# Audio tower layer on one core: maxima computed 11 heads ahead, the gate from an exponential, row sends spread over the slots

## The chip, the cores and the metric

One core of one Trainium2 chip. The metric is device time of one execution in microseconds (us), median of several runs; lower is better. Engines: TensorE (PE, its weight loads PEld), VectorE (DVE), ScalarE (ACT), GpSimd (POOL) and the DMA-issuing queue of SyncE (SP).

## The reference

Input x is (8, 375, 128). A time-delay convolution with context 5 gives 371 positions of 256 channels per batch, then ReLU and batch norm. Then causal attention with 16 heads of size 16 on the layer-normed h, and a mixture of experts on the layer-normed result:

```python
h = relu(windows(x) @ W.T + b); h = gamma * (h - mean) * rsqrt(var + eps) + beta   # (8, 371, 256)
q, k, v = split(layernorm(h) @ attn_W + attn_b)          # 16 heads of 16
prob = softmax(where(key <= query, k q / 4, -1e4), keys)
h = h + (prob v) @ out_W + out_b
xf = layernorm(h)
probs = softmax(xf @ gate_w.T); top 4 of 16 experts, weights renormalised
moe = sum_e combine[e] * ((silu(xf @ w1[e].T) * (xf @ w3[e].T)) @ w2[e].T)
shared = (silu(xf @ sw1.T) * (xf @ sw3.T)) @ sw2.T
return h + moe + shared
```

## The kernel before

The order on every engine is written out by hand; semaphores tie the engines together. Work goes batch by batch in ten unrolled steps, s = -2 to 7. In step s an engine interleaves, head by head (h = 0 to 15): **F**, the front of batch s + 2 (convolution at heads 2 to 4, layer norm, transposes at 6 to 8, Q and K projections at 10, 11, 14 and after the heads, V projections at the end); **M**, the softmax maxima of batch s + 1; **X**, exponentials, masking, value products and output projection of batch s; **R**, the routing of batch s - 1.

Q and K are split into three bf16 parts each. The parts (`qkp`) are stored by SP to `qk_scratch` and loaded back as stacks `Qs`, `Ks` with 96 rows (six pairs of parts, 16 channels each), in two halves of eight heads: per half one store and 12 loads (L374 to L381). M makes a head's scores with queries on partitions (L541 to L551), VectorE reduces them (L1094 to L1097), and after eight heads splits the negated maxima into three bf16 parts (L1139 to L1145), TensorE transposes them (L627), ScalarE copies them (L888), and SP sends three rows into `Qs` (L369), where the score product X (L561) adds them as three more rows of its contraction. The maxima of a head stand before, in the step before that of its exponentials, at the same head number. Every queue is in order: SP handles, for each half, first the maxima of the half and then the front's store and loads.

GpSimd masks the exponentials (L1442, L1445) and sends normalised rows of the routed batch by indirect DMA to the experts' regions (`expert_rows`, L1431), one send a head, 12 a batch. `row_i` is overwritten (L1084) only when the sends before have landed.

The feed-forward runs in 132 slots of 128 rows, 24 of the shared expert and 108 of experts, in `ORDER`. A slot is: load rows (SP), transpose (L769), copy (ACT L959), hidden product (L783), silu (ACT L966), multiply (DVE L1298), transpose (L791), copy (DVE L1293), output product (L797), scaling (DVE L1324), and for an expert's slot an indirect send of results (POOL L1516). Eight row buffers (`DEEP`) go round. In the last step, s = 7, slots 0 to 13 stand beside heads 2 to 15, slots up to 23 (`TIGHT` = 24) around the rest of the step with one bank for the hidden product; from 24 on with two banks. The sends of batch 6 follow in GpSimd's queue at the end of step 7 (four, then the inverse deviations, then eight), those of batch 7 with the results of slots 33 to 44, one each. At the end the four results of each row are gathered and added (L1363 to L1530).

ScalarE's Exp and Silu need different tables; each change between them loads one (ACT_TABLE_LOAD).

## Time and profile before

| what | value |
|---|---|
| median of 3 runs | 805.05 us (804.0 to 808.3) |
| profiled execution | 808.25 us, span 806.5 us |
| PE busy | 623.9 us (77%) |
| DVE busy | 517.3 us (64%) |
| POOL busy | 414.9 us (51%) |
| ACT busy | 305.9 us (38%) |
| granted TensorE clock, mean | 0.902 |

The span is one profiled execution, from the first to the last instruction; the profiled execution's own time stands beside it. Busy shares are means over stages that are bound differently. In the rows below a time is a start counted from the span's start, followed by a length; "[x <-y]" is idle time of the engine before the row and what ended it.

### The profile page before, as it was taken

The numbers are of one execution on the slowest core, as the hardware profiler recorded it, in microseconds if no ns is written. First come the engines' busy times: TensorE is split into PE (matmuls) and PEld (weight loads), VectorE is DVE, ScalarE is ACT, GpSimd is POOL, SyncE is SP. The second block draws the span as 40 slices with busy tenths as digits, with TensorE's granted clock in tenths as the row PEclk, the third lists the DMA queues.
The fourth block names the chain that finished last, engine by engine and source line by source line (L and its number), as shares of the span: only waits on it lengthen the run. The fifth ranks groups of instructions, "written<-read, shape, count | busy, mean of one in ns | idle before, by whom it ended". The sixth has DMA issues, their size and how long they took to land.

```text
span 806.5 us, 14272 instructions
## 1 busy us (share of the span) xinstructions
PE 623.9 (77%) x4020; PEld 444.8 (55%) x4020; DVE 517.3 (64%) x1823; ACT 305.9 (38%) x622; POOL 414.9 (51%) x643
## 2 busy tenths in 40 slices
PE   4838499998988979899876777877769999989300
PEld 3425265665656646566553554656557888878200
DVE  3318376596876967769673433455646778867595
ACT  0301236264452633626442799414213444433000
POOL 3303154354956938669381542263566536545475
PEclk9759889999999999999996999998979999999655
DMA  4073742927549275492791521243565535544495
GB/s 147 28 114 39 124 58 58 138 111 126 120 94 160 61 126 122 91 158 68 121 298 70 153 68 53 63 133 99 175 185 148 173 109 159 147 137 123 156 411 208
DMA packets 87660, 103.54 MB, mean 128 GB/s; under 512 B 14200, under 2 KB 77639, under 8 KB 87201
## 3 DMA queue, kind: packets, MB, share of 16 engines
q1 hardware_dynamic: 70833, 73.01, 39.9%
q0 software_dynamic: 11840, 24.98, 9.6%
q10 hardware_dynamic: 4912, 4.65, 2.1%
q8 instruction: 35, 0.57, 0.3%
q14 instruction: 40, 0.33, 0.2%
HBM read 59.57 MB, written 44.63 MB: 129 GB/s over the span
## 4 chain that ended last, share of the span: by engine, by line
PE 36%; POOL 19%; DMA 14%; issue 8%; ACT 7%; DVE 6%; SPq 5%; another core or an unknown queue 3%; POOLq 0%; DVEq 0%; ACTq 0%
PE ex L783 11%; POOL expert_rows L1431 7%; PE pv L797 6%; DMA Ks<-qk_scratch 6%; DMA qk_scratch<-qkp 5%; SPq L381 5%; PE work L591 3%; PE work L769 3%; POOL P L1442 3%; POOL total L1530 3%; POOL P L1445 2%; ACT P L848 2%; PE mx L791 2%; ACT L966 2%
## 5 line engine op out<-in xcount | busy, mean ns | idle before, releaser
L1516 POOL DMA_INDIRECT results<-scaled,place_i x108 | 106.5, 986 | 94.0 <-issue 47.4
L848 ACT ACTIVATE P<-ex 128x742 f32<-128x742 f32 x128 | 100.9, 788 | 78.8 <-PE ex L563 74.7
L783 PE MATMUL ex<-w,rowsT 128*128 (+1 forms) x432 | 117.2, 395 | 8.1 <-ACT rowsT L959 4.5
L1431 POOL DMA_INDIRECT expert_rows<-n,row_i x96 | 101.7, 1059 | 20.5 <-issue 20.2
L1442 POOL TENSOR_SCALAR_AFFINE_SELECT P<-P 128x256 f32<-128x256 f32 x128 | 52.3, 409 | 102.8 <-ACT P L848 102.0
L1094 DVE TENSOR_REDUCE nmax<-mx 128x1 f32<-128x371 f32 x128 | 68.5, 535 | 39.7 <-PE mx L542 38.7
L783 PEld LDWEIGHTS ex<-w,rowsT 128*128 128x128 f32 x432 | 76.4, 197 | 17.7 <-issue 11.3
L1293 DVE COPY hiddenT<-mx 128x128 f32<-128x128 f32 x132 | 38.3, 290 | 73.2 <-PE mx L791 39.9
L797 PE MATMUL pv<-w,hiddenT 128*128 (+1 forms) x264 | 82.9, 397 | 0.2 <-issue 0.2
L959 ACT ACTIVATE rowsT<-work 128x256 f32<-128x256 f32 x132 | 50.7, 384 | 82.8 <-PE work L769 55.2
L591 PE MATMUL work<-convw,xT 128*128 128x256 f32 (+1 forms) x240 | 64.0, 420 | 6.8 <-DVE u L1102 6.4
L541 PE MATMUL mx<-mask_bf,ident_bf 128*128 128x115 bf16 x128 | 29.0, 226 | 47.0 <-DMA Ks<-qk_scratch 29.2
L1464 POOL TENSOR_TENSOR rstd<-mv,neg_half 128x1 f32<-128x1 f32 (+1 forms) x48 | 27.9, 581 | 68.1 <-DVE mv L1168 66.6
L591 PEld LDWEIGHTS work<-convw,xT 128*128 128x128 f32 (+1 forms) x240 | 48.8, 212 | 15.6 <-DVE u L1102 6.8
L1324 DVE TENSOR_SCALAR scaled<-pv,factor 128x256 f32<-128x256 f32 x108 | 52.0, 481 | 7.5 <-PE pv L797 5.7
L966 ACT ACTIVATE silu<-ex 128x128 f32<-128x128 f32 x108 | 29.9, 277 | 67.3 <-PE ex L783 47.2
L769 PE MATMUL work<-ident,rows 128*128 128x128 f32 x264 | 53.0, 284 | 2.4 <-issue 2.0
L1097 DVE TENSOR_REDUCE nmax<-mx 128x1 f32<-128x256 f32 x128 | 52.8, 413 | 0.0
L541 PEld LDWEIGHTS mx<-mask_bf,ident_bf 128*128 128x128 bf16 x128 | 13.2, 103 | 70.2 <-DMA Ks<-qk_scratch 32.7
L575 PE MATMUL pv<-P,V 128*32 128x371 f32 (+2 forms) x768 | 47.8, 382 | 4.7 <-POOL P L1445 4.2
L612 PE MATMUL work<-n1T,wqkv 128*128 128x371 f32 x128 | 47.5, 498 | 0.6 <-ACT n1T L857 0.5
L797 PEld LDWEIGHTS pv<-w,hiddenT 128*128 128x128 f32 x264 | 41.7, 199 | 10.7 <-issue 2.1
(207 smaller groups left out, 1390.5 us busy)
## 6 DMA issues: line engine op xcount, KB each, us to landing
rows<-expert_rows SPq DMA_DIRECT2D x108, 134.5 KB
yc<-results SPq DMA_DIRECT2D x24, 512.0 KB, 11.2
qk_scratch<-qkp SPq DMA_DIRECT2D x16, 556.5 KB, 5.1
Qs<-qk_scratch SPq DMA_DIRECT2D x96, 92.8 KB, 3.7
Ks<-qk_scratch SPq DMA_DIRECT2D x96, 92.8 KB, 5.5
w<-w_in SPq DMA_DIRECT2D x3, 2176.0 KB
expert_rows<-n SPq DMA_DIRECT2D x24, 128.0 KB
rows<-expert_rows SPq DMA_DIRECT2D x24, 128.0 KB
```

Source lines behind the costliest of these rows:

```text
L591: mm = pe.matmul(w[0:ROWS[t], 0:D], xT[:, 128 * t + c:128 * t + c + ROWS[t]], convw[:, c, :], start=(c == 0), stop=(c == CONTEXT - 1))
L769: mm = pe.transpose(rowT_place(j)[:, 128 * c:128 * (c + 1)], rows[:, u, 128 * c:128 * (c + 1)], ident[:])
L783: mm = pe.matmul(hid_place(j), rowsT[:, j % 2, 128 * c:128 * (c + 1)], w13[:, c, bass.ds(expert[n], 1), :].rearrange("p a h -> p (a h)") i ...
L797: pe.matmul(y_place(j), hiddenT[:, j % 2, :], w2[:, bass.ds(expert[n], 1), :].rearrange("p a d -> p (a d)") if kind == "expert" else w2[:, ...
L848: nc.scalar.activation(P[:, h % 8, :, :], ex[:, :, 0:T], ACT.Exp).then_inc(exp_done, 1)
L959: nc.scalar.activation(rowsT[:, j % 2, :], rowT_place(j), ACT.Copy).then_inc(rowT_copied, 1)
L1094: nc.vector.tensor_reduce(nmax[:, 2, h:h + 1], mx[:, 0, 0:T], AX.X, ALU.max, negate=True).then_inc(mxa_done, 1)
L1097: nc.vector.tensor_reduce(nmax[:, 1, h:h + 1], mx[:, 1, 128:384], AX.X, ALU.max, negate=True).then_inc(mxb_done, 1)
L1324: nc.vector.tensor_scalar(scaled[:, j % DEEP, :], y_place(j), factor[:, j % DEEP, 0:1], None, ALU.mult).then_inc(y_scaled, 1)
L1431: nc.gpsimd.indirect_dma_start(out=expert_rows, out_offset=bass.IndirectOffsetOnAxis(ap=row_i[0:ROWS[t], n:n + 1], axis=0), in_=n2[0:ROWS[ ...
L1442: nc.gpsimd.affine_select(out=blocks, in_=blocks, pattern=[[0, 2], [1, 128]], compare_op=ALU.is_ge, fill=0.0, base=0, channel_multiplier=-1)
L1516: nc.gpsimd.indirect_dma_start(out=results, out_offset=bass.IndirectOffsetOnAxis(ap=place_i[:, u:u + 1], axis=0), in_=scaled[:, u, :], in_ ...
```

## The change

- **Maxima ahead.** The maxima of a head are made 11 heads before its exponentials (`LEAD`), so heads 11 to 15 of batch s stand beside heads 0 to 4 of step s, and heads 0 to 10 of batch s + 1 beside heads 5 to 15. Splits are at heads 5 and 13, transposes and copies at 6 and 14. SP sends the second half first in a step, the first half behind the front's first half (in step -1 behind both halves).
- **Stacks.** The Q and K weights are put in the order (channel, head) by ScalarE into `wqk`, so that a stack row of eight heads is one run of 6,144 bytes (`TP` = 384 columns); nine loads a half.
- **Prologue.** `vec` is loaded before `wqkv`; the scaling moves to ScalarE; V is cleared at head 9 of step -2; the bias is folded after the projections; step -1 has 11 heads of maxima from head 9 on.
- **Gate.** In slots below `TIGHT` ScalarE computes exp(-x), and VectorE 1/(1 + exp(-x)) * x * y in four operations.
- **Slots.** Slots beside heads start at head 6 (10 of them), `TIGHT` is 20; the last six shared slots stand among the experts'; of batch 6's sends eight stand ahead of the inverse deviations; batch 7's sends go with every second slot from 30 on.

```diff
+Q_RUNS = [(3, 0, 0), (2, 1, 3 * HS), (1, 2, 5 * HS)]
+K_RUNS = [(3, 0), (2, 3 * HS), (1, 5 * HS)]
+FIRST_BESIDE = 6
+AFTER_HEADS = H - FIRST_BESIDE
+TIGHT = AFTER_HEADS + 10
+SENDS_AT = LAST_ROUTE + 9
+ORDER = [("shared", n) for n in range(BESIDE)] + [("expert", n) for n in range(EARLY + LATE)]
+for n in range(BESIDE, SHARED):
+    ORDER.insert(SENDS_AT + 6 + 4 * (n - BESIDE), ("shared", n))
-TIGHT = 24
+LEAD = 11
+FIRST_MAXIMA = H + NT + 1 - LEAD
...
-            for dst, src in ((wqkv, wqkv_d), (qkb, qkb_d)):
-                sp.dma_start(dst[:], src).then_inc(const_in, 16)
             sp.dma_start(vec[:].rearrange("p a d -> p (a d)"), vec_d.partition_broadcast(128)).then_inc(vec_in, 16)
+            sp.dma_start(wqkv[:], wqkv_d).then_inc(wqkv_in, 16)
+            for d in range(HS):
+                sp.dma_start(qkb[HH * d:HH * (d + 1)], qkb_d[bass.ds(d, HH, step=HS)]).then_inc(wqkv_in, 16)
...
+                if X:
+                    send_maxima(s, 1)
+                if M and not F:
+                    send_maxima(m, 0)
+                for half in range(2):
+                    if F:
+                        wait_apart(sp, parts_ready, 4 * f + 2 * half + 2)
+                        wait_apart(sp, stack_in[half], 16 * LOADS * f)
+                        sp.dma_start(qk_scratch[half].rearrange("q a p t -> p q a t"),
+                                     qkp[:, :, :, half, :]).then_inc(qk_stored[half], 16)
+                        if X:
+                            wait_apart(sp, ex_ready, H * s + (half + 1) * HH)
+                        wait_apart(sp, qk_stored[half], 16 * (f + 1))
+                        for copies, part, row in Q_RUNS:
+                            for c in range(copies):
+                                sp.dma_start(stack_rows(Qs[p], row + HS * c, HS, half),
+                                             scratch_rows(half, 0, part, 1)).then_inc(stack_in[half], 16)
+                        for parts, row in K_RUNS:
+                            sp.dma_start(stack_rows(Ks[p], row, HS * parts, half),
+                                         scratch_rows(half, 1, 0, parts)).then_inc(stack_in[half], 16)
+                    if M and F and half == (0 if X else 1):
+                        send_maxima(m, 0)
...
-                    if M:
-                        maxima_scores_a(h)
                     if X:
                         exp_scores(h)
-                    if M:
-                        maxima_scores_b(h)
+                        if ahead(s, h)[0] < B:
+                            maxima_scores(*ahead(s, h))
+                    if s == -1 and h >= FIRST_MAXIMA:
+                        maxima_scores(0, h - FIRST_MAXIMA)
-                    if M and h == 9:
-                        transpose_maxima(0)
+                    if X and h == H - LEAD + 1:
+                        transpose_maxima(s, 1)
+                    if X and M and h == H - LEAD + HH + 1:
+                        transpose_maxima(m, 0)
-                    if beside and h >= 2:
-                        slot(h - 2)
+                    if beside and h >= FIRST_BESIDE:
+                        slot(h - FIRST_BESIDE)
...
+                if j < TIGHT:
+                    nc.scalar.activation(silu[:, j % 2, :], hid_place(j)[:, 0:HID], ACT.Exp, scale=-1.0).then_inc(silu_ready, 1)
+                else:
+                    nc.scalar.activation(silu[:, j % 2, :], hid_place(j)[:, 0:HID], ACT.Silu).then_inc(silu_ready, 1)
...
+                nc.vector.tensor_scalar(silu[:, j % 2, :], silu[:, j % 2, :], 1.0, None, ALU.add).then_inc(gate_chain, 1)
+                dve.wait_ge(gate_chain, 3 * j + 1)
+                nc.vector.reciprocal(silu[:, j % 2, :], silu[:, j % 2, :]).then_inc(gate_chain, 1)
+                dve.wait_ge(gate_chain, 3 * j + 2)
+                nc.vector.tensor_tensor(silu[:, j % 2, :], silu[:, j % 2, :], hid_place(j)[:, 0:HID],
+                                        ALU.mult).then_inc(gate_chain, 1)
+                dve.wait_ge(gate_chain, 3 * j + 3)
                 nc.vector.tensor_tensor(hidden[:, j % 2, :], silu[:, j % 2, :], hid_place(j)[:, HID:2 * HID],
                                         ALU.mult).then_inc(hidden_ready, 1)
...
-                    for n in range(TOPK):
+                    for n in range(2 * TOPK):
                         send(n2s[1 - p], n, late_sent)
...
-                if first_send <= j < first_send + NT * TOPK:
-                    send(n2s[1], j - first_send, late_sent)
+                if j >= SENDS_AT and (j - SENDS_AT) % 2 == 0 and (j - SENDS_AT) // 2 < NT * TOPK:
+                    send(n2s[1], (j - SENDS_AT) // 2, late_sent)
```

## Rows read from the trace of the kernel before

**Rows 1.** The page, costliest groups: line engine op, tiles xcount | busy, mean | idle.

```profile
L541 PE MATMUL mx<-mask_bf,ident_bf 128*128 128x115 bf16 x128 | 29.0, 226 | 47.0 <-DMA Ks<-qk_scratch 29.2
```

**Rows 2.** Timeline of the first 40 us: start, length, engine, line, what [idle before, releaser].

```profile
13.10 0.43 DVE L996 TENSOR_SCALAR wqkv<-wqkv 128x512 f32<-128x512 f32 x1 [9.78 <-DMA gate<-gate_in]
...
16.79 1.34 DVE L1009 MEMSET V<- 128x1536 f32 x1 [0.27 <-issue]
...
18.72 4.61 PE L591 MATMUL work<-convw,xT 128*115 128x256 f32 x10 [6.38 <-DVE u L1102]
```

**Rows 3.** Timelines of TensorE and GpSimd at the starts of steps.

```profile
52.89 0.28 PE L541 MATMUL mx<-mask_bf,ident_bf 128*128 128x115 bf16 x1 [13.06 <-DMA Ks<-qk_scratch]
...
56.66 1.91 PE L591 MATMUL work<-convw,xT 128*128 128x256 f32 x4
...
80.50 1.64 POOL L1470 TENSOR_TENSOR qkp<-r,qkp 128x371 bf16<-128x371 f32 x2 [9.73 <-ACT qkp L872]
...
99.28 0.28 PE L541 MATMUL mx<-mask_bf,ident_bf 128*128 128x115 bf16 x1 [7.34 <-DMA Ks<-qk_scratch]
...
398.12 0.23 PE L541 MATMUL mx<-mask_bf,ident_bf 128*128 128x115 bf16 x1 [1.28 <-DMA Ks<-qk_scratch]
```

**Rows 4.** Timeline of TensorE at the end of a full step.

```profile
394.51 2.32 PE L619 MATMUL work<-wqkv,n1T 128*128 128x256 f32 x8
```

**Rows 5.** Timelines of the last step and of the slots.

```profile
444.61 0.32 PE L561 MATMUL ex<-Qs,Ks 99*128 99x371 bf16 x1
...
514.40 1.03 PE L783 MATMUL mx<-w,rowsT 128*128 128x256 f32 x4
...
515.79 0.28 DVE L1298 TENSOR_TENSOR hidden<-silu,mx 128x128 f32<-128x128 f32 x1
...
532.19 1.03 PE L783 MATMUL ex<-w,rowsT 128*128 x4
...
751.09 1.24 PE L797 MATMUL pv<-w,hiddenT 128*128 x4
```

**Rows 6.** Timeline of ScalarE inside a head of the last step.

```profile
481.40 1.28 ACT L966 ACT_TABLE_LOAD   x1
...
482.99 1.28 ACT L848 ACT_TABLE_LOAD   x1
```

**Rows 7.** Hidden products (L783, four a slot) by stretch; columns: stretch, length, PE, PEld.

```profile
532.00:548.00 16.00, 4.09 (x12) 2.54 (x12) 0.82 0.52 158
...
573.00:604.00 31.00, 11.70 (x36) 7.11 (x36) 0.83 0.63 194
...
620.00:720.00 100.00, 61.64 (x240) 40.71 (x239) 1.00 0.50 146
```

**Rows 8.** Timeline of SP's DMA issues in a full step.

```profile
386.76 2.71 SPq L381 DMA_DIRECT2D Qs<-qk_scratch  x6
```

**Rows 9.** The page, DMA issues: what, xcount, KB each, us from issue to landing.

```profile
qk_scratch<-qkp SPq DMA_DIRECT2D x16, 556.5 KB, 5.1
...
vec<-vec_in SPq DMA_DIRECT2D x1, 768.0 KB, 7.9
...
cols<-cols_in SPq DMA_DIRECT2D x1, 2.0 KB, 2.4
```

**Rows 10.** Timeline of TensorE, the score product of head 5.

```profile
407.65 0.32 PE L561 MATMUL ex<-Qs,Ks 99*128 99x371 bf16 x1
```

**Rows 11.** Timeline of a full step at heads 8 and 9.

```profile
368.90 0.32 PE L561 MATMUL ex<-Qs,Ks 99*128 99x371 bf16 x1
...
372.48 0.34 PE L627 MATMUL work<-ident_bf,nm_parts 128*24 128x128 bf16 x3
...
373.57 2.01 SPq L369 DMA_DIRECT2D Qs<-nmT  x3
```

**Rows 12.** Groups of VectorE by line: busy, mean ns of one.

```profile
L1152 DVE RECIPROCAL rden<-work 128x12 f32<-128x12 f32 x32 | 7.1, 223 | 3.8 <-PE work L583 3.6
...
L1059 DVE RECIPROCAL esum<-esum 128x3 f32<-128x3 f32 x8 | 1.4, 176 | 0.3
```

**Rows 13.** Timeline of GpSimd, results, from the first on.

```profile
539.36 1.03 POOL L1516 DMA_INDIRECT results<-scaled,place_i  x1 [0.31 <-issue]
...
543.29 0.98 POOL L1516 DMA_INDIRECT results<-scaled,place_i  x1 [0.30 <-issue]
544.58 0.98 POOL L1516 DMA_INDIRECT results<-scaled,place_i  x1 [0.30 <-issue]
```

More of the change, by code:

```diff
@@ L23 @@
 K_PART = [0, 1, 2, 0, 1, 0]
+Q_RUNS = [(3, 0, 0), (2, 1, 3 * HS), (1, 2, 5 * HS)]
+K_RUNS = [(3, 0), (2, 3 * HS), (1, 5 * HS)]
+LOADS = sum(copies for copies, _, _ in Q_RUNS) + len(K_RUNS)
 SROWS = HS * len(Q_PART)
@@ L88, in work_plan @@
     for s in range(-2, B):
-        n = sum(stages(s)[stage] for _, _, stage in WORK) % 2
-        for name, k, stage in WORK:
+        units = FIRST_WORK if s < 0 else WORK
+        n = sum(stages(s)[stage] for _, _, stage in units) % 2
+        for name, k, stage in units:
             if stages(s)[stage]:
@@ L398, in _, with send_maxima @@
-            steps(sp, step)
+            def send_maxima(b, half):
+                sp.wait_ge(evac["mt"], 2 * b + half + 1)
+                for i in range(PARTS):
+                    sp.dma_start(Qs[b % 2][SROWS + i:SROWS + i + 1, half * HH:(half + 1) * HH, 0:T],
+                                 nmT[i * HH:(i + 1) * HH, 0:T]).then_inc(nmax_in[half], 16)
             slot_regs = [sp.alloc_register(f"row{u}") for u in range(DEEP)]
             region_regs = [sp.alloc_register(f"region{e}") for e in range(E)]
-            sp.wait_ge(pad_sent, 16)
@@ L423, in pad_region @@
+            steps(sp, step)
             def pad_region(e):
@@ L810, in _ @@
             steps(pe, step)
-            for j in range(H + 2 + NT, SLOTS):
+            for j in range(AFTER_HEADS + 4 + NT, SLOTS):
                 slot(j)
@@ L904, in step @@
                                           ones_bf[0:H * NT, :]).then_inc(ones_in, 16)
+                if F and not M:
+                    act.wait_ge(wqkv_in, 16 * (1 + HS))
+                    for c in range(KC):
+                        for qk in range(2):
+                            nc.scalar.activation(wqk[:, c, qk, :].rearrange("p (a d h) -> p a d h", a=2, d=HS),
+                                                 wqkv[:, c, qk, :].rearrange("p (a h d) -> p a d h", a=2, d=HS), ACT.Copy,
+                                                 scale=1.0 if qk else HS ** -0.5)
+                    nc.scalar.activation(qkb[:, 0, :], qkb[:, 0, :], ACT.Copy, scale=HS ** -0.5).then_inc(prep, 1)
                 beside = s == B - 1
@@ L1217, in step @@
                         residue(2)
-                    if beside and h >= 2:
-                        slot(h - 2)
+                    if beside and h >= FIRST_BESIDE:
+                        slot(h - FIRST_BESIDE)
                 if F:
                     residue(3)
-                if M:
-                    split_maxima(1)
+                if F and not M:
+                    dve.wait_ge(fold_ready, 1)
+                    nc.vector.tensor_tensor(out_b, out_b, pv[:, 0, 0:D], ALU.add).then_inc(bias_ready, 1)
+                if s == -1:
+                    for h in range(H - FIRST_MAXIMA, LEAD):
+                        maxima(0, h)
+                        if h == HH - 1:
+                            split_maxima(0, 0)
                 if beside:
-                    slot(H - 2)
-                    slot(H - 1)
+                    slot(AFTER_HEADS)
+                    slot(AFTER_HEADS + 1)
                 if X:
```

255 lines of the change are left out of this document (131 added, 124 removed).

## The prediction

> **What bounds the kernel now.** I read the chain that ended last first. It has no single owner: matrix products, GpSimd's row sends and the DMAs of the Q and K stacks take turns in it. So a gain has to be looked for stage by stage, and the span falls into four stages; for each I took the timeline of the engine that the waits name.
>
> The first is the prologue, up to the first exponential at 99.3 us. TensorE stands 6.4 us behind VectorE, which clears V before it evacuates the first convolution [rows 2]; then 13.1 us and 7.3 us behind the K stack [rows 3]. The second is the seven attention steps, to 444.6 us, where the product that waits is again the first maxima product of a step: 29.2 us in all behind Ks [rows 1], of which 20.4 us are those two, so 8.8 us are left for the later steps. The third is the last attention step with the first feed-forward slots beside it: 87.6 us from its first score product to the hidden product of slot 24 [rows 5]. Here ScalarE changes its table twice a head, at 1.28 us each: once for the silu line, once for the exponentials' [rows 6]. The fourth is slots 24 to 131: 219 us for 108 slots (532.19 to 751.1 [rows 5]), while the undisturbed stretch does 60 slots in 100 us or better [rows 7]. After it come 55 us of gathering and adding, which the change does not touch.
>
> **Part 1: prologue.** V is cleared after the norms, not ahead of the first evacuation; `vec` is asked for before `wqkv`; the scaling of the weights goes to ScalarE. VectorE now begins at 13.1 us, held until the last constant has landed, and evacuates only after the last clearing, at 18.3. I estimate its start at 8 to 9 us (vec is then the third transfer, issued at 1.7 us, and took 7.9 us as the fifth [rows 9]) and its first evacuation at 9.7 us: 8.6 us off. The 16 small qkb transfers cost SP 16 x 0.45 = 7.2 us [issue cost as in rows 8] and delay wo and gate, which nobody needs before the biases are folded. The weights are needed at about 20 us, the copies end near 15; that cover gone, each microsecond counts fully. The two V memsets (1.34 us each) lie in the 3 us in which VectorE waits for the first Q/K products; nothing is charged.
>
> In step -1 the convolution of batch 1 stood behind the 13.1 us wait and three heads of maxima (52.9 to 56.7) [rows 3]; the maxima now start at head 9. So the last split of its first half moves from 80.50 + 1.65 = 82.15 us to 82.15 - 8.6 - 13.1 - 3.8 = 56.6 us. But the maxima of batch 0 are now sent by SP behind both halves of batch 1. A store takes 5.1 us to land [rows 9]; six loads take 2.71 us to issue [rows 8], so nine take 4.1. Chain: 56.6 + 5.1 + 4.1 + 5.1 + 4.1 = 75.0, the last of three maxima transfers is issued 2 x 0.67 = 1.3 later and lands after 2.4: 78.7. First exponential 78.7 in place of 99.3: **-20.5 us**, bounds -14 and -26 by how much of the folding and the interleaved maxima falls on it.
>
> **Part 2: maxima 11 heads ahead.** The stack of the next batch is now needed at head 5, not at head 0. From 394.51 + 2.32 = 396.8 us, the end of a step, the stack was 1.3 us late [rows 3, 4]; five heads are 9.5 us even in the shortest step (398.12 to 407.65) [rows 3, 10], so the wait goes: -8.8 us over the later steps. The same products and reductions stay. Each stack transfer reads and writes runs of 6 KB where it had 742 bytes; off the path now, so worth nothing.
>
> What is late next is the second half of the maxima. Heads 11 to 15 are done beside heads 0 to 4, split at head 5, transposed at head 6, and needed by the score product of head 8. Before, that path had a whole half step. Its cost: transposes at 372.48, SP begins at 373.57, so 1.1 us; two more issues of 0.67; then a small transfer from issue to landing, 2.4 us [rows 9, 11]: 1.1 + 1.3 + 2.4 = 4.8 us. On TensorE, from the transposes behind head 6 to the product of head 8 there is one head with a transpose, about 2.2 us in a full step (368.90 is head 8 [rows 11]). That leaves a stall of 2.0 to 2.6 us in each of the six full steps, 13 us, and 1 us in step 6, which stands behind GpSimd later anyway. GpSimd is nearly level with TensorE at heads 8 to 12, so the stall also delays its masks and isn't won back. Sum of part 2: -8.8 + 14 = **+5 us**; bounds -9 (a stall wholly covered) and +15.
>
> The first half is split at head 13 and sent behind the nine loads of the first half stack. In rows: 386.76 + 4.1 + 1.3 + 2.4 = 394.6, against 396.8. It is in time by 2.2 us.
>
> A rule bears on this. The 2.4 us row is of a transfer of 2 KB from HBM. The Trainium skill (DMA: Bandwidth & Descriptors, Anatomy of one DMA) gives a fixed cost of about 2.0 us whatever the size, for the GpSimd path. By it the path is 4.4 us, the stalls 10 us in place of 14, and the sum 4 us lower.
>
> **Part 3: the last step.** Heads 0 to 5 carry five maxima and no slot: 9.5 us to head 5 [rows 10], one more head and the table's waits, 13 us. Then come ten heads with slots 0 to 9 and ten tight slots, 10 to 19, all of which share one hidden bank: the next hidden product waits until the gate has read the last. The loop is now 1.39 from product to multiply (514.40 to 515.79), the multiply's 0.28 [rows 5] and 0.15 back = 1.8 us. The change adds an addition (0.20, between the small operations of rows 12 and that multiply), a reciprocal, a multiply (0.28), and three semaphore gaps of 0.04. The reciprocal of 128 elements stands nowhere. Lower bound: any 128x128 operation, 0.28. But 3 elements take 176 ns and 12 take 223 [rows 12], 5.2 ns for each more element, so 128 take 0.176 + 125 x 0.0052 = 0.83 us, or 1.05 if the PSUM source hides some. I take 0.90: a loop of 3.3 us. VectorE's own work in a slot is then 2.9 us, under it.
>
> So 13 + 10 x 3.3 + 1 for two value products + 10 x 3.3 + 3.5 for the three residual slots = 83.5 us to slot 20, and 4 slots at 1.63 (100 us over 60, less the few records that are missing) [rows 7] to slot 24: 90. Before: 87.6. **+3 us**, although the table loads are gone, because fewer slots lie beside the heads and each has grown. With the cheap reciprocal the loop is 2.7 and the term -9.
>
> The Trainium skill (VectorE: DVE Perf Modes, First, the fixed hardware budget) says that the reciprocal is an iterative divide with a repeat count of 8. Taken as 8 cycles an element, at the 0.96 GHz it gives, 128 elements would be 1.07 us, an estimate: the term would be +6. The two rows agree with it roughly.
>
> **Part 4: the sends.** 108 slots at 1.63 are 176 us, so 43 of the 219 us are lost. GpSimd's first result leaves only at 539.36, behind eight sends that follow the last norms; the eight row buffers fill, and three slots take 16 us: 11 lost. Between 573 and 604 it does a send and a result for each slot, 2.6 us, and 9 slots take 31 us: 16 lost [rows 7]. Now four sends remain behind the norms, and a send comes at every second slot: 2 x 1.29 + 1.3 = 3.9 us [rows 13] for two slots of 3.26. The lag of 0.6 x 12 = 7.7 us fits nearly in the ring. I give back 9 of the 11 and 5 of the 16: **-14 us**; bounds 0 and -22, since in these stretches ScalarE and VectorE also wait for something the trace can't name.
>
> Sum: -20.5 + 5 + 3 - 14 = -26.5 us. The profiled execution took 808.25 us, 0.4% over the median of 805.05; from the median, **778.5 us**.
>
> **Rivals.** (a) The stall at head 8 is covered, or the reciprocal costs what a multiply does: -14 or -12, so 764 to 766, both 752. For it: the masks lag anyway; against it: the two rows of the reciprocal and the 4.8 us. 0.27. (b) Spreading the sends gives nothing back, since the unnamed waits come with the sends and paddings themselves, whose number stays: +14, 792. 0.15. (c) Slower than before: the first half of the maxima, which SP sends behind a store and nine loads, comes late for head 0 of each of seven steps. It has 2.2 us in hand; to eat 26.5 us it must slip by 2.2 + 3.8 = 6 us, which long runs into single partitions could do; with 8 us, 819 us. Nothing in the rows shows it. 0.04. (d) The tables are loaded all the same, twice a head: 10 x 2.56 = 26 us, and the change is worth nothing: 804. Against it: the copies between load and load need none. 0.02. My forecast, 770 to 786: 0.52.
>
> The range is 756 to 798: it takes in most of (a) and (b). Within 0.5% (4 us) of before is about what a measurement of this kernel can't tell from no change. Faster 0.93, same 0.04, slower 0.03.
>
> **What would show it.** First exponential near 79 us; no wait of a maxima product for Ks; a wait of about 2 us before the score product of head 8 in steps 0 to 5, behind the maxima's transfer; a DVE reciprocal of 0.8 to 1.05 us and silu-line activations 3.3 us apart in the tight slots; no table load between heads; the first result near slot 20 and 14 us less for slots 24 to 131. I am wrong if head 8 doesn't wait, if the reciprocal is under 0.5 us, or if the tail of unnamed waits stays whole.

## The result, and the profile after

| | median of 10 runs | span of the profiled execution | mean granted clock |
|---|---|---|---|
| before | 806.19 us (803.25 to 814.02) | 806.5 us | 0.902 |
| after | 865.76 us (860.03 to 869.36) | 863.8 us | 0.867 |

The ratio is 1.0725, 95% interval 1.0683 to 1.0766: 60 us slower, where 26.5 us less was forecast. The stages of the two profiled executions, in us, cut at the first score product of steps 0, 6 and 7 and at ScalarE's gate activations of slots 24 and 131:

| stage | before | after | difference | forecast |
|---|---|---|---|---|
| start to first score product | 99.7 | 81.7 | -18.0 | -20.5 |
| six full steps (0 to 5) | 298.7 | 376.6 | **+77.9** | +4 |
| step 6 | 46.3 | 46.8 | +0.5 | +1 |
| step 7 to slot 24 | 92.3 | 104.4 | +12.1 | +3 |
| slots 24 to 131 | 213.3 | 197.6 | -15.7 | -14 |
| rest | 56.3 | 56.7 | +0.4 | 0 |

The prediction cut the last step at the hidden product of slot 24, before at 532.19 and now at 608.41 us: by that cut the last step grew by 15.7 us and the slots behind it lost 19.3.

So one stage turned the sign. First the waits of TensorE in the whole changed kernel (engine, line, what released it: us in total, times, longest); here L604 is the score product, L626 the transposes of a value group, L634 the convolution, L832 the hidden product:

```profile
PE ex L604 <- DMA Qs<-nmT: 31.5, 8, 12.8
PE mx L832 <- DVE hidden L1383: 18.0, 16, 2.0
PE work L626 <- DVE next_row L1127: 16.5, 7, 3.0
PE work L634 <- DMA xT<-xT_in: 15.3, 6, 3.8
```

The waits for the K stack [rows 1] are gone, as intended. The hidden products belong to the last step. The other three also reach into the six full steps, but not whole: 11.9 of the 31.5 us for the maxima lie there (12.8 are in the prologue and 6.9 in step 6), 13.2 of the 16.5 at L626 and 11.5 of the 15.3 for the block. The next two views, kernel before and kernel after, give the six full steps (from:to, length, busy time of PE, PEld, DVE, ACT, POOL with instructions, granted clock as a share of 2.4 GHz, DMA share, GB/s):

```profile
99.66:147.95 48.29, 43.78 (x326) 29.03 (x324) 33.71 (x101) 21.87 (x38) 21.36 (x48) 0.94 0.49 71
147.95:196.26 48.31, 45.21 (x353) 30.89 (x351) 36.94 (x126) 22.98 (x41) 21.62 (x48) 0.96 0.60 123
196.26:246.82 50.56, 44.32 (x354) 29.74 (x352) 38.58 (x127) 22.91 (x41) 34.56 (x60) 1.00 0.59 112
246.82:298.24 51.42, 45.63 (x353) 30.63 (x351) 38.40 (x126) 22.91 (x41) 34.48 (x60) 0.97 0.61 114
298.24:348.45 50.21, 45.62 (x352) 30.62 (x351) 38.41 (x126) 22.91 (x41) 34.46 (x60) 0.97 0.56 110
348.45:398.34 49.89, 44.32 (x353) 29.68 (x351) 38.37 (x126) 22.91 (x41) 34.48 (x60) 1.00 0.62 115
```

```profile
81.65:137.22 55.57, 48.34 (x324) 30.67 (x325) 33.14 (x99) 21.74 (x37) 20.83 (x48) 0.85 0.20 49
137.22:199.06 61.84, 50.94 (x353) 33.80 (x352) 36.90 (x127) 23.03 (x41) 21.42 (x49) 0.86 0.39 102
199.06:265.99 66.93, 54.58 (x352) 35.80 (x351) 38.43 (x127) 23.06 (x41) 34.54 (x61) 0.80 0.37 88
265.99:328.83 62.84, 50.61 (x353) 33.35 (x352) 37.82 (x127) 22.84 (x41) 34.47 (x61) 0.86 0.39 93
328.83:395.79 66.96, 54.33 (x352) 35.48 (x351) 38.43 (x127) 23.06 (x41) 34.34 (x61) 0.80 0.36 87
395.79:458.27 62.48, 51.14 (x352) 33.64 (x351) 37.83 (x127) 23.03 (x41) 34.47 (x61) 0.86 0.38 93
```

TensorE executes the same instructions (324 to 326 in the first step, 352 to 354 in the others), yet is busy 309.9 us in place of 268.9. The clock accounts for these 41 us: it falls to between 0.80 and 0.86, and busy time multiplied by the mean clock, 0.84 and 0.97, is about 260 us in both kernels. The other 37 us are new idle time. VectorE, ScalarE and GpSimd did the same work in the same time, and the DMA share fell.

Where in a step? Between successive score products, step 2 before (196.26) and after (199.06) differ at three places: head 2 (3.8 us, then 8.6), heads 6 to 8 (6.2, then 12.2), heads 13 and 14 (4.1, then 10.1). The first is the convolution, which waits for its input block `xT`. The timelines of the changed kernel at head 2 show it (start, length, engine, line, what, and in brackets the idle time before it with its releaser; rows of SP, ScalarE's queue and TensorE):

```profile
191.51 0.38 SPq L437 DMA_DIRECT2D qk_scratch<-qkp  x1
194.78 3.53 SPq L444 DMA_DIRECT2D Qs<-qk_scratch  x6
198.36 1.35 SPq L447 DMA_DIRECT2D Ks<-qk_scratch  x3
199.26 0.36 ACTq L946 DMA_DIRECT2D xT<-xT_in  x1
205.45 4.60 PE L634 MATMUL work<-convw,xT 128*128 128x256 f32 x10 [2.57 <-DMA xT<-xT_in]
211.36 2.32 PE L634 MATMUL work<-convw,xT 128*128 128x256 f32 x10
```

And the same in the kernel before:

```profile
192.85 0.39 SPq L374 DMA_DIRECT2D qk_scratch<-qkp  x1
199.74 2.71 SPq L381 DMA_DIRECT2D Qs<-qk_scratch  x6
199.99 2.40 PE L591 MATMUL work<-convw,xT 128*128 128x256 f32 x10 [0.23 <-DMA xT<-xT_in]
```

Before, the loads of the second half stack went out 6.9 us after the store; now they go out 3.3 us after it, and so ahead of the transfer of the next input block, which lands 6.2 us after it was asked for. In the kernel before it was asked for at 195.52 and its convolution began at 199.99, 4.5 us later and with a wait of 0.23 us: it was only just in time there. That the loads start sooner fits the page's row of the store in the changed kernel, 3.2 us to landing where [rows 9] have 5.1:

```profile
qk_scratch<-qkp SPq DMA_DIRECT2D x16, 576.0 KB, 3.2
```

TensorE stands 2.57 us, and then the convolution takes 4.60 us in place of 2.40. The clock in stretches of 2 us in the changed kernel (columns as above):

```profile
202.00:204.00 2.00, 0.88 (x8) 0.50 (x7) 1.40 (x5) 0.79 (x1) 1.79 (x4) 0.95 0.93 193
204.00:206.00 2.00, 0.55 (x1) 0.50 (x2) 0.00 (x0) 0.00 (x0) 1.80 (x4) 0.50 1.10 292
206.00:208.00 2.00, 2.00 (x6) 1.64 (x5) 0.00 (x0) 0.00 (x0) 0.38 (x1) 0.50 0.33 103
208.00:210.00 2.00, 2.00 (x6) 1.45 (x6) 0.00 (x0) 0.00 (x0) 0.00 (x0) 0.50 0.00 0
210.00:212.00 2.00, 2.00 (x15) 1.72 (x14) 1.56 (x5) 1.16 (x2) 0.86 (x2) 0.84 0.00 0
```

The granted clock falls to 1.2 GHz (0.50) while TensorE stands, and stays there for some 5 us of uninterrupted work after the wait ended at 205.45. The waits at head 13 (of step 1, two rows) and at heads 6 to 8 (of step 2, three rows), TensorE's timeline:

```profile
181.39 0.55 PE L626 MATMUL work<-ident,oT_raw 128*128 128x128 f32 x3 [1.90 <-DVE next_row L1127]
183.58 2.84 PE L654 MATMUL work<-n1T,wqk 128*128 128x371 f32 x4 [0.56 <-ACT nmT L937]
223.11 0.44 PE L642 MATMUL work<-ident,n 128*128 128x128 f32 x2 [1.04 <-DVE o L1217]
224.27 0.50 PE L669 MATMUL work<-ident_bf,nm_parts 128*24 128x128 bf16 x3 [0.72 <-DVE logit L1079]
228.59 0.49 PE L604 MATMUL ex<-Qs,Ks 99*128 99x371 bf16 x1 [1.72 <-DMA Qs<-nmT]
```

The last is the stall at head 8 that was forecast, close to its size (1.7 to 2.5 us, where 2.0 to 2.6 stood). The four rows above it were not forecast: TensorE waits for the engine that has to empty one of the two work banks. At head 13 this comes from the list that gives out the banks, which was changed too, as the run bank_order shows (the projection of the second row takes 2.84 us; at the full clock it takes 1.41). At heads 6 to 8 the bank of the third row has the same neighbour in the list as before; what is new is that VectorE splits the maxima there (218.93 to 220.48) ahead of the operation waited for. No run separates these causes.

### The profile page after: what moved, and what is told of

Read it like the earlier page. It is cut to its first block and busy times, and to the rows that moved or that the text cites. A ratio compares the mean times of both kernels' runs of the same rounds, so it can differ in the third digit from the quotient of the medians.

```text
span 863.8 us, 14278 instructions
## 1 busy us (share of the span) xinstructions
PE 652.9 (76%) x4020; PEld 460.8 (53%) x4020; DVE 543.9 (63%) x1880; ACT 276.4 (32%) x601; POOL 412.8 (48%) x643
## 5 line engine op out<-in xcount | busy, mean ns | idle before, releaser
L897 ACT ACTIVATE P<-ex 128x742 f32<-128x742 f32 x128 | 100.8, 787 | 101.5 <-PE ex L606 95.7
L832 PE MATMUL ex<-w,rowsT 128*128 (+1 forms) x448 | 117.6, 385 | 6.0 <-ACT rowsT L1021 3.3
L1516 POOL DMA_INDIRECT expert_rows<-n,row_i x96 | 102.2, 1065 | 20.5 <-issue 20.5
L832 PEld LDWEIGHTS ex<-w,rowsT 128*128 128x128 f32 x448 | 77.0, 192 | 14.6 <-issue 5.4
L634 PE MATMUL work<-convw,xT 128*128 128x256 f32 (+1 forms) x240 | 69.4, 449 | 15.3 <-DMA xT<-xT_in 15.3
L846 PE MATMUL pv<-w,hiddenT 128*128 (+1 forms) x264 | 80.6, 388 | 0.2 <-DVE resid L1407 0.2
L604 PE MATMUL ex<-Qs,Ks 99*128 99x371 bf16 x128 | 47.3, 369 | 37.6 <-DMA Qs<-nmT 31.5
L634 PEld LDWEIGHTS work<-convw,xT 128*128 128x128 f32 (+1 forms) x240 | 52.5, 226 | 26.3 <-issue 16.7
L654 PE MATMUL work<-n1T,wqk 128*128 128x371 f32 x128 | 57.4, 584 | 3.9 <-ACT nmT L937 3.4
L618 PE MATMUL pv<-P,V 128*32 128x371 f32 (+2 forms) x768 | 53.9, 420 | 2.3 <-POOL P L1530 2.3
L589 PE MATMUL mx<-Ks,Qs 96*128 96x371 bf16 x128 | 46.5, 363 | 0.0
L1165 DVE TENSOR_TENSOR u<-work,vec 128x256 f32<-128x256 f32 (+1 forms) x24 | 10.2, 424 | 57.3 <-PE work L634 57.3
## 6 DMA issues: line engine op xcount, KB each, us to landing
yc<-results SPq DMA_DIRECT2D x24, 512.0 KB, 10.8
```

The costliest lines, as they stand in the source:

```text
L618: mm = pe.matmul(pv[32 * j:32 * j + VW, values_bank(s, g), q0:T], V[p][:, kt, h, :], probs, start=(kt == 0), stop=(kt == NT - 1))
L634: mm = pe.matmul(w[0:ROWS[t], 0:D], xT[:, 128 * t + c:128 * t + c + ROWS[t]], convw[:, c, :], start=(c == 0), stop=(c == CONTEXT - 1))
L654: mm = pe.matmul(w[:, 0:T], wqk[:, c, qk, 128 * half:128 * (half + 1)], n1T[:, c, 0:T], start=(c == 0), stop=(c == KC - 1))
L832: mm = pe.matmul(hid_place(j), rowsT[:, j % 2, 128 * c:128 * (c + 1)], w13[:, c, bass.ds(expert[n], 1), :].rearrange("p a h -> p (a h)") i ...
L846: pe.matmul(y_place(j), hiddenT[:, j % 2, :], w2[:, bass.ds(expert[n], 1), :].rearrange("p a d -> p (a d)") if kind == "expert" else w2[:, ...
L897: nc.scalar.activation(P[:, h % 8, :, :], ex[:, :, 0:T], ACT.Exp).then_inc(exp_done, 1)
```

## The experiments

Theory A: a late operand costs TensorE twice, the wait and then a stretch at 1.2 GHz; what made operands late are the block `xT`, the order of banks and the maxima. Theory B: only the waits count. Theory C: another engine sets the steps. "Before" is the kernel before, measured on the same chip beside each run; its medians were 804.63, 806.66, 809.37 and 804.23 us. "Less than the change" compares a median with the change's 865.76 us; as the medians of the kernel before differ by 5 us among themselves, such a difference is good to some 5 us.

| run | median us | ratio to before (95%) |
|---|---|---|
| early_x | 834.55 | 1.0358 (1.0274 to 1.0442) |
| bank_order | 849.67 | 1.0556 (1.0469 to 1.0642) |
| filler | 853.39 | 1.0597 (1.0508 to 1.0686) |
| silu_back | 855.26 | 1.0612 (1.0512 to 1.0712) |
| lead13 | 815.64 | 1.0108 (1.0073 to 1.0144) |
| lead13_x | 796.78 | 0.9885 (0.9821 to 0.9949) |
| lead13_x_silu | 791.35 | 0.9780 (0.9723 to 0.9837) |
| before_sends | 807.18 | 0.9993 (0.9955 to 1.0032) |
| before_late_x | 807.35 | 1.0009 (0.9951 to 1.0066) |
| before_gate | 812.43 | 1.0033 (0.9982 to 1.0085) |
| sends_back | 865.43 | 1.0766 (1.0694 to 1.0837) |
| lead13_sends_first | 772.60 | **0.9595** (0.9518 to 0.9671) |
| before_later_x | 840.54 | 1.0446 (1.0359 to 1.0533) |
| stack_after_x | 834.79 | 1.0370 (1.0288 to 1.0453) |
| filler_heads | 853.70 | 1.0581 (1.0439 to 1.0722) |

**early_x**

```diff
-                if F:
+                if F and s <= 0:
                     # the load of batch f
...
+                    if X and F and f + 1 < B and h == 8:
+                        load_x(f + 1)
```

> The change with one edit: the input block xT of the next batch is asked for at head 8 of the step before, instead of at the step's start (five of the six full steps; the first stays). Theory A (a product that arrives at a wait loses twice: the wait, and then TensorE runs at half the granted clock): the waits for xT (15.3 us in six steps, 13 of them in these five) go, and with them the slow convolution (4.6 us in place of 2.4), 4.8 us a step, 24 us in all: about 842 us, ratio to the kernel before 1.045. Theory B (the wait alone is lost): 13 us, 853 us. Theory C (nothing of the step is set by xT, GpSimd or VectorE follow right behind): 863 to 866 us.

Measured 31 us less than the change. Head 2 of steps 1 to 5, which took 7.1 to 8.8 us, now takes 3.3; the six steps together fell from 376.6 to 346.3. Theory A, and more than it asked for; C, which asked for 863 us or more, is out. (The waits in these five steps were 11.5 us; the expectation's 15.3 counts one of 3.8 us in the prologue.)

**bank_order**

```diff
...
-("rk", 0, "R"), ("mt", 0, "M"), ("onorm", 2, "E"), ("qk", 2, "F"),
+("rk", 0, "R"), ("onorm", 2, "E"), ("mt", 0, "M"), ("qk", 2, "F"),
...
```

> The change with one edit: in the list that gives out the two work banks, the transposes of the first half of the maxima stand behind the transposes of the third group of values, as the instructions do, not ahead. The third group then no longer waits until VectorE has read the ranks. Theory A (wait and slow clock): the 16.5 us of waits at head 13 and about as much slow clock go, less about 1 us a step because the transposes of the maxima now wait for the ranks: 838 to 845 us. Theory B (the wait alone): about 855. Theory C: the wait only moves to the transposes of the maxima one head later, 863 to 866 us.

16 us less: head 13, 3.3 to 4.7 us in steps 1 to 5, now takes 1.4, some 14 us in all. Another 6 us went at head 2 of steps 1 and 2 (8.0 and 8.6 us, now 4.6 and 5.9), and other heads gave some back. The median lies between A and B, since part of the wait moves on: the waits of maxima products for VectorE rose from 5.3 to 10.8 us.

**filler**

```diff
                     w = bank("conv", t)
+                    if t == 0 and X:
+                        for _ in range(6):
+                            pe.matmul(w[:, 0:D], ident[:], convw[:, 0, :], start=True, stop=True)
                     if t == 0:
                         pe.wait_ge(x_in, 16 * (f + 1))
```

> The change with six extra matrix products (2.3 us at the full clock) into the convolution's own bank ahead of its wait for xT, in each of the six full steps; they are overwritten. Theory A (TensorE's clock falls because it stood still): the convolution runs at the full clock, 2.4 us in place of 4.6, and what follows too; 2 to 3 us a step, 12 to 18 us in all, so 848 to 854 us although there is more work. Theory B (being late is all, the clock falls for another reason): 865 to 869 us.

12 us less with more work: each of its four runs (851.4 to 856.3 us) is under the lowest of the change (860.0). The granted clock in step 2 of this run, over the same place, and then TensorE's timeline with the filler and the convolution:

```profile
203.50:205.50 2.00, 2.00 (x11) 1.77 (x10) 0.00 (x0) 0.00 (x0) 1.81 (x4) 1.00 0.67 216
205.50:207.50 2.00, 2.00 (x13) 1.74 (x12) 0.19 (x1) 0.00 (x0) 0.54 (x1) 1.00 0.22 69
```

```profile
202.36 2.75 PE L633 MATMUL work<-convw,ident 128*128 128x256 f32 x12
204.95 2.32 PE L637 MATMUL work<-convw,xT 128*128 128x256 f32 x10
```

The clock stays at 1.00 and the convolution takes 2.32 us. Nothing was done to the block's transfer; only the standstill is gone. That rules out B, which asked for 865 to 869 us.

**silu_back** (Silu for all slots; no exponential, addition, reciprocal, extra multiply)

```diff
-                if j < TIGHT:
-                    nc.scalar.activation(silu..., hid_place(j)[:, 0:HID], ACT.Exp, scale=-1.0)
...
-                if j >= TIGHT:
+                if True:
                     # one multiply by the second half
```

> The change with Silu on ScalarE for every slot, without the exponential, the addition, the reciprocal and the extra multiply; slots, sends and the attention steps stay as changed. By the prediction's terms the tight slots 10 to 19 take 1.8 us in place of 3.45 (-16 us) and the ten heads with a slot get 2.56 us of table loads back, of which VectorE's 1.4 us less work takes a part (+3 to +8): 853 to 861 us. Rival: the loop of a head with a slot is bound by the scores and not by the gate, then the loads cost their whole 2.56 us in ten heads and it ends at 870 us or over.

10.5 us less by the medians, but the intervals of the two ratios overlap (1.0512 to 1.0712 and 1.0683 to 1.0766); from step 7's first score product to slot 20 the profile has 90.7 us in place of 96.8. The table loads came back, 1.28 us twice a head, and most heads with a slot then take 3.9 to 4.3 us; with the exponential 3.4 to 3.9. The tight slots go the other way: most are 2.5 us apart or less, against 3.45. So in this pair of profiles the gate cost about 6 us; what its heads gained was less than what the tight slots lost.

**lead13**

```diff
-LEAD = 11
+LEAD = 13
...
-         ("onorm", 0, "E"), ("lg", 0, "R"), ("n1t", 0, "F"), ("mt", 1, "E"), ("n1t", 1, "F"),
+         ("mt", 1, "E"), ("onorm", 0, "E"), ("lg", 0, "R"), ("n1t", 0, "F"), ("n1t", 1, "F"),
...
-         ("qk", 1, "F"), ("rk", 0, "R"), ("mt", 0, "M"), ("onorm", 2, "E"),
+         ("qk", 1, "F"), ("mt", 0, "M"), ("rk", 0, "R"), ("onorm", 2, "E"),
...
+                        if h - FIRST_MAXIMA == HH - 1:
+                            split_maxima(0, 0)
```

> The change with the maxima 13 heads ahead in place of 11, and the two work banks given out in the order of the instructions (the transposes of the maxima stand ahead of the value groups at heads 4 and 12). The second half of the maxima is then sent two heads earlier. Theory A (the stall of 1.7 to 2.5 us at head 8 with the two short waits ahead of it puts TensorE on the slow clock; heads 6 to 8 take 11.9 us where they took 6.3 before the change): the 5.6 us of each full step go, 34 us, and the 16 us of the bank order: about 818 us. Theory B (only the measured wait for the maxima, 12 us in six steps, and the waits at head 13 go): about 838. Theory C (the stall moves: the stack is now needed at head 3 and is late there, or VectorE's chain is late everywhere): 850 us, what the bank order alone gave.

50 us less than the change; steps 0 to 5 took 313.5 us. Heads 6 to 8 fell from 12.2 to 6.3 us in step 2, and the wait at head 8 is gone in all six full steps.

**lead13_x** (the edits of lead13 and early_x)

> The same, with the input block asked for at head 8 of the step before. Theory A: another 31 us, as that edit gave alone: about 787 us, a step near 49 us. Rival: the steps are then bound by GpSimd or by the K stack and give back less than half of it: 802 us or over.

19 us less than lead13, not 31: in two of the five steps the block had hardly been late any more (head 2 took 4.0 and 4.1 us). Each of the last three full steps now takes 50.2 us and the six 298.8, what they took in the kernel before (298.7). TensorE stands idle in them 29.6 us, against 29.8: the 8.2 us for the K stack are gone, and short waits of under 1 us each, for ScalarE, VectorE and GpSimd, have taken their place. So even with the new stalls mended, taking away the wait for the K stack gained nothing in the six steps. What sets their length now was not tested.

**lead13_x_silu**

> The same, with Silu in every slot in place of the exponential, addition, reciprocal and two multiplies. Taken alone that gave 10.5 us, and the last step does not depend on the steps before it: about 776 us, under the kernel before. Rival: 787, if the gate's gain came only through the slower clock.

5.4 us less than lead13_x, half of silu_back's 10.5 and close to the 6.1 of its profile; in this pair of profiles the stretch to slot 20 takes 90.3 us in place of 95.7. Both expected times started from 787 us, which lead13_x missed by 10; as gains, 10.5 us or none, the result lies between them. The intervals of the two ratios just overlap.

**before_sends**

```diff
...
+ORDER = [("shared", n) for n in range(BESIDE)] + [("expert", n) for n in range(EARLY + LATE)]
+for n in range(BESIDE, SHARED):
+    ORDER.insert(SENDS_AT + 6 + 4 * (n - BESIDE), ("shared", n))
...
-                    for n in range(TOPK):
+                    for n in range(2 * TOPK):
...
-                if first_send <= j < first_send + NT * TOPK:
+                if j >= SENDS_AT and (j - SENDS_AT) % 2 == 0 and (j - SENDS_AT) // 2 < NT * TOPK:
```

> The kernel before with the sends and the shared slots spread as in the change and nothing else (last step, gate, maxima and prologue as before). The prediction's part 4 gives 14 us: 792 us, ratio 0.983. After the change slots 24 to 131 took about 19 us less than before, of which a part may come from elsewhere. Rival (b) of the prediction, the unnamed waits stay: 804 to 806 us.

No gain. Slots 24 to 48 fell from 71.6 to 61.2 us, but 48 to 72 rose from 41.9 to 47.5, 72 to 131 by 2.7 and the last step to slot 24 by 2.6: the ten microseconds went back elsewhere.

**before_late_x** (the load behind head 0's exponential)

> The kernel before with one edit: in the six full steps ScalarE asks for the next input block behind its first exponential and not at the start of the step, some 3 us later; no work is added. The block lands about 5.9 us after it is asked for, so the convolution should wait some 3 us a step, which it never did in the kernel before. Theory A (wait and then a slow clock): 3 us of waiting and 2 to 3 us more at 1.2 GHz in each of six steps, 30 to 36 us: 837 to 843 us. Theory B (the wait alone): 18 us, 825 us. Theory C (GpSimd or VectorE set the step and swallow it): 806 to 812 us.

A miss of the experiment: nothing became late. Asked for at 244.35 us, the block was there at 247.62, 3.3 us later, while the stack's loads began only at 246.89. So it tells nothing of the clock, but it shows that the block can land in 3.3 us; after it came before_later_x and stack_after_x.

**before_gate** (the exponential gate in the 24 slots of the kernel before)

> The kernel before with the exponential gate in its 24 slots beside the last step and nothing else. The two table loads of each head (2 x 1.28 us) go, the tight loop of slots 14 to 23 grows from about 1.9 to 3.45 us. Theory from the run with Silu put back (the gate cost 6 to 10 us there): 812 to 817 us. The prediction's own terms: fourteen heads with a slot save up to 2 us each, ten tight slots lose 1.5: 806 minus 28 plus 15, so 793 us at best.

The ratio, 1.0033 with an interval of 0.9982 to 1.0085, is -1.5 to +7 us: within the noise, at the edge of the first theory and far from the 13 us less of the prediction's terms.

**sends_back** (the change, with the sends and shared slots as before)

> The change with the sends and the shared slots of the kernel before (eight sends behind the last norms, twelve in consecutive slots, shared slots together), all else as changed. If the 16 us that slots 24 to 131 gained come from spreading: 880 us. If they come from the longer last step, in which GpSimd works off its queue, as the kernel before with spread sends (no gain) suggests: 864 to 870 us.

Nothing lost that the noise would show: the ratio is 1.0766 where the change has 1.0725, and the intervals overlap. With before_sends (0.9955 to 1.0032) this shows, from both sides, that the spreading is not worth the 14 us forecast. In the profile slots 24 to 131 take 206.0 us, 8.4 more than in the change, and the last step to slot 24 takes 100.4, 4.0 less.

**lead13_sends_first** (lead13_x_silu with SP's order changed)

```diff
+                if X:
+                    send_maxima(s, 1)
                 if s == B - 2:
                     # the waits for, and loads of, w13
...
-                if X:
-                    send_maxima(s, 1)
...
+                        if s == -1 and half == 1:
+                            send_maxima(m, 0)
                         wait_apart(sp, qk_stored[half], 16 * (f + 1))
...
-                    if M and F and half == (0 if X else 1):
+                    if M and F and X and half == 0:
                         send_maxima(m, 0)
```

> The kernel with 13 heads of lead, the early input block and Silu, with SP's order mended at two places: in step -1 the first half of batch 0's maxima goes out between the store and the nine loads of the second half stack, and in step 6 the maxima go out ahead of the 2 MB of expert weights. The first score product waited 13 us for maxima whose three transfers SP issued 10 us after they were ready, the one of head 8 in step 6 waited 7.3 us. Theory A: the first exponential comes near 72 us in place of 82.8 and step 6 is 7 to 8 us shorter: 791 less 18, 773 us. Rival: the second half of the K stack, not the maxima, is late next: 784 to 791 us.

773 us were expected, 772.6 measured. The first score product comes at 74.4 us in place of 82.8 in lead13_x_silu, and step 6 is 8 us shorter than there (41.3 in place of 49.6). In the change, the maxima of the prologue are ready at 67.0 and issued only at 75.84 us. Those of step 6 are ready at 471.5 and issued at once, at 471.54, but free head 8 only at 478.97: the expert weights were asked for at 459.70, and the DMA engines are 99% busy from 470 to 476. Rows of the change (the copy of the maxima, SP, the first score product):

```profile
66.53 0.47 ACT L937 ACTIVATE nmT<-work 24x371 bf16<-24x371 bf16 x1
71.78 2.62 SPq L444 DMA_DIRECT2D Qs<-qk_scratch  x6
75.84 2.12 SPq L390 DMA_DIRECT2D Qs<-nmT  x3
81.65 0.49 PE L604 MATMUL ex<-Qs,Ks 99*128 99x371 bf16 x1 [12.79 <-DMA Qs<-nmT]
```

And of this run:

```profile
68.67 2.12 SPq L390 DMA_DIRECT2D Qs<-nmT  x3
73.58 3.27 SPq L446 DMA_DIRECT2D Qs<-qk_scratch  x6
74.43 0.49 PE L606 MATMUL ex<-Qs,Ks 99*128 99x371 bf16 x1 [4.34 <-DMA Qs<-nmT]
```

**before_later_x** (the load behind head 2's exponential)

> The kernel before; in the six full steps the next input block is asked for behind the third exponential (head 2), with no work added. Asked for behind the first exponential it still landed in time, because it takes only about 3 us. Now it is asked for when the convolution would begin, so TensorE should stand 3 to 4 us in each of six steps. Theory A (a slow clock follows the wait): 20 us of waits and 2 to 3 us a step at 1.2 GHz on top, 36 us: 843 us, and the granted clock of a step falls from 0.97 to near 0.85. Theory B (the wait alone): 20 us, 827 us, and the clock stays.

840.5 us, near A's 843 and 12 over B's 827 to 829 (its own base of 804.2 and the 24.4 us of waits). In this otherwise unchanged kernel, TensorE's waits for the block sum to 24.4 us in six steps, the six steps take 330.2 us in place of 298.7 and TensorE is busy 277.1 in place of 268.9. The timeline and the windows at one of the places:

```profile
265.40 0.33 ACTq L897 DMA_DIRECT2D xT<-xT_in  x1
269.53 4.20 PE L591 MATMUL work<-convw,xT 128*128 128x256 f32 x10 [3.89 <-DMA xT<-xT_in]
```

```profile
268.00:270.00 2.00, 0.47 (x1) 0.50 (x2) 0.00 (x0) 0.00 (x0) 0.98 (x1) 0.50 1.17 188
270.00:272.00 2.00, 2.00 (x6) 1.55 (x6) 0.00 (x0) 0.00 (x0) 0.00 (x0) 0.50 1.08 168
```

The slow clock adds 8.2 us to 24.4 of waiting, a third; the mean clock fell to 0.94, not 0.85. In the change 41 us of clock go with 37 of idling. A step has one long wait here and several in the change; that this makes the difference is a reading that no run tests.

**stack_after_x**

```diff
                         wait_apart(sp, qk_stored[half], 16 * (f + 1))
+                        if X and half == 1 and f + 1 < B:
+                            sp.wait_ge(x_in, 16 * (f + 2))
```

> The change with one added wait: in five of the six full steps SP issues the nine loads of the second half stack only when the next input block has landed. The stack is not needed before head 13 of the next step. Theory A (the block lands late because the loads are on the same DMA engines: they begin 3.3 us after the store, where they began 6.9 us after it before, and so now lie on the block's 187 KB): it lands in about 3 us, the convolution does not wait, 26 to 31 us less as with the early block: 835 to 840 us. Theory B (the block is slow by itself, or is asked for too late): the waits stay and the stack is later too: 866 us or over.

31 us less with an added wait. Its rows at the same place:

```profile
193.54 0.33 ACTq L948 DMA_DIRECT2D xT<-xT_in  x1
196.03 2.65 SPq L446 DMA_DIRECT2D Qs<-qk_scratch  x6
196.96 2.32 PE L636 MATMUL work<-convw,xT 128*128 128x256 f32 x10
```

SP goes on at 196.03, so the block landed within 2.5 us, and the convolution doesn't wait. The collision is the cause of the late block. The store that lands sooner (3.2 us for 5.1) lets the loads start sooner; whether its longer runs make it land sooner was not taken apart.

**filler_heads** (ten products into `pv`'s idle bank at heads 6 to 8)

> The change with ten extra matrix products (0.38 us each) into an idle bank in each of the six full steps, ahead of the waits of heads 6 to 8: three, two and five. Theory A (TensorE's clock falls because it stands still): heads 6 to 8 run at the full clock, 2 to 3 us less a step in spite of 3.8 us more work where it stood 3.7 us: 848 to 856 us. Theory B: the fillers only add what exceeds the waits: 866 to 872 us.

12 us less than the change, with 3.8 us more work a step: in the six steps the waits for the maxima fall from 11.9 to 3.7 us, since the fillers stand in their place, and the score product of head 8 in step 2 takes 0.33 us in place of 0.49. Each of the four runs (845.6 to 858.5 us) is under the lowest of the change and under B's 866, but the intervals of the two ratios overlap. It points to A; filler and before_later_x show it.

## Why the prediction was wrong

**The prologue** was right in its chain and 2.5 us off in its sum: 18.0 us gained for 20.5. (The 99.3 that the prediction calls the first exponential is the first maxima product of step 0; the first exponential moved from 100.53 to 82.49 us.) The chain came to the maxima at 75.84 us, where 75.0 was reckoned, and from there to the first score product it took 5.8 us, where 3.7 stood. Its order was the costly part: the maxima lay ready for 8.8 us behind SP's store and loads, and with them sent first the first score product comes at 74.4.

**The maxima ahead** (part 2) is the step that failed. What it names came true: no wait for the K stack, a wait of 1.7 to 2.5 us at head 8, 11.9 us in the six steps where 13 stood. But its sum of +5 us, with bounds of -9 and +15, became +77.9 in the six steps. It priced one stall at its bare length and put everything else at nothing. Three things were left out of it:

1. The clock, 41 of the 77.9 us. The working priced the stall at its length. In the change TensorE still works at 1.2 GHz for 3.6 to 6.2 us after each of the five waits for the block. The trace of the kernel before had the like: a 1.9 us wait ends at 246.59 us, and the windows behind it give

```profile
246.00:248.00 2.00, 1.37 (x10) 0.73 (x10) 0.93 (x3) 0.67 (x1) 0.00 (x0) 1.00 1.10 278
248.00:250.00 2.00, 1.82 (x11) 1.06 (x11) 1.46 (x5) 0.91 (x2) 1.55 (x3) 0.64 0.09 30
250.00:252.00 2.00, 2.00 (x10) 1.61 (x8) 0.92 (x3) 0.79 (x1) 1.78 (x4) 0.50 0.58 144
```

The fall comes here some 2 us after the wait. The Trainium skill (TensorE: Matmul & The Clock Gate, HAM oscillation — how this bites in real kernels) tells of a loop in which each wait for a transfer brings the half clock back; its example waits 3 to 5 us. The traces agree with the loop, but waits of 1.9 to 2.9 us were enough for it here. The prediction did not weigh it.

2. The block `xT`. The edit was costed by the queue it touches, SP, while its loads share the DMA engines with a transfer of ScalarE's queue. "Off the path now, so worth nothing" was said of the store and loads, which then started early and met the block; 31 us (early_x, stack_after_x).

3. The bank list. The prediction doesn't name the move of ("mt", 0) and ("mt", 1) in it. It makes the value group of head 13 wait for the ranks (16 us, bank_order). What it has to do with heads 6 to 8 stays open: lead13 gives another 34 us there, for the greater lead and the new order together.

The times of 2 and 3 include the clock that their waits cost. And the 8.8 us that part 2 counted as gained were not: with the stalls mended the six steps take 298.8 us, 298.7 before (lead13_x).

Rival (c), the only slower one, was the wrong mechanism: the first half of the maxima is never late for head 0 of a later step. Where part 2 tries a landing of 2.0 us in place of 2.4, its sum is off in itself: 0.4 us less for seven stalls is 3 us, not 4.

**The last step** was mis-sized: +12.1 us to slot 24 instead of +3 (its sum, 90 against 87.6, is 2.4). The reciprocal was right, 0.95 us where 0.90 was taken, and so was the loop, 3.45 us where 3.3 stood. The reciprocal in a tight slot of the change:

```profile
530.52 0.95 DVE L1378 RECIPROCAL silu<-silu 128x128 f32<-128x128 f32 x1
```

Heads 0 to 5 took 17.8 us instead of 13. And between two gate activations of the tight slots, at 562.33 and 569.99, lie 7.7 us in place of 3.45; the trace gives VectorE's idle time in it to no known releaser, and the gap is there with Silu too (562.43 to 569.69). It goes with the eight sends that the change puts ahead of the inverse deviations. In sends_back, with four there, the same two activations are 3.45 us apart, and in before_sends, with eight, one gap of 8.7 us appears (503.22 to 511.90) where the kernel before has 4.2. How the sends hold up VectorE stays open. The extrapolation from 3 and 12 elements was good; the Trainium skill (VectorE: DVE Perf Modes, First, the fixed hardware budget) with its repeat count of 8 gives 1.07 us, an estimate, and the trace's 0.95 decides.

**The sends** look right (-15.7 for -14) and are not; that is luck. Rival (b), that spreading gives nothing back, was true in its result; its reason was not tested. Spread or not, the total is the same in both kernels within the noise. Of the 15.7 us, 7.3 are there without the spreading too (206.0 in sends_back, 213.3 before), beside a last step that is 8.1 us longer. The last step and the slots together are 305.6 us before, 306.2 in before_sends, 306.4 in sends_back and 302.0 after the change: 3.6 less in all, where -11 was forecast.

## What to carry to other kernels

Price a wait of TensorE at more than its length: read the granted clock behind the waits that the kernel already has. Here the clock added a third to single waits (before_later_x) and more than their length to several in one step (the change). When a stall is removed, list what landed during it on every queue, and look for transfers that will now run side by side; here an added wait that keeps them apart was worth 31 us. Where buffers are given out by a list, check its order against the instructions; and a stage that got shorter is a gain only together with the stage ahead of it.

## What the runs showed that was not expected

Six products a step whose results are thrown away make the changed kernel 12 us faster; ten at another place seem to do the same. A 187 KB block lands within 2.5 us when the stack loads are held back and in 6.2 us behind nine of them. A reciprocal of 128x128 takes 0.95 us, 3.4 times a multiply of that size (0.28). The wait for the K stack is gone in lead13_x, and the six full steps take as long as with it. And the change, with 13 heads of lead, the banks given out in order, the block early, Silu kept, and the maxima ahead of the stack's loads and of the expert weights, takes 772.6 us: 0.9595 of the kernel before.
